# Graph network on one core: local rows of the convolutions in the tables, bias terms in PSUM

**Profile.** The page is one execution under the profiler, slowest core; times in us unless marked ns, Lnnn a source line. Parts: engine busy times, 40 slices in busy tenths (PEclk is TensorE's granted clock), DMA queues, the critical chain, the costliest instruction groups (busy, mean ns, idle before and its releaser), DMA issues. The chain is left out here.

```text
span 2610.8 us, 42520 instructions
## 1 busy us (share of the span) xinstructions
PE 1832.8 (70%) x9807; PEld 1553.8 (60%) x9807; DVE 1780.9 (68%) x6794; ACT 1253.9 (48%) x3555; POOL 1815.3 (70%) x1778
## 2 busy tenths in 40 slices
PE   5888898288888897999999946665555544444443
PEld 5766776177777775888888845554555422323332
DVE  6999999177777775899999957665666633333332
ACT  6999999133343343777777734433434311010100
POOL 7777677777777775744444167776777677777777
PEclk9999999599999998999999966766676655555555
DMA  9999997255555554555555466664545422222221
GB/s 220 250 289 294 355 337 266 81 171 180 189 179 192 185 178 149 168 201 198 191 188 190 141 188 200 209 197 150 163 150 155 147 79 78 78 79 78 73 82 52
DMA packets 293032, 453.74 MB, mean 174 GB/s; under 512 B 49248, under 2 KB 187262, under 8 KB 292788
## 3 DMA queue, kind: packets, MB, share of 16 engines
q1 hardware_dynamic: 227778, 363.33, 43.6%
q0 software_dynamic: 59648, 85.12, 11.6%
q10 hardware_dynamic: 5362, 2.57, 0.4%
HBM read 275.70 MB, written 193.30 MB: 180 GB/s over the span
## 5 line engine op out<-in xcount | busy, mean ns | idle before, releaser
L1299 PE MATMUL c_t_ps<-ident,state 128*128 128x128 f32 x588 | 250.1, 425 | 553.1 <-DMA state<-h_table,slot_idx 433.9
L1246 DVE TENSOR_TENSOR_SCAN c_agg_t<-joins,c_agg_t,c_t_ps 128x128 f32<-128x128 uint8 x585 | 278.3, 476 | 521.1 <-PE c_t_ps L1301 516.4
L1188 POOL DMA_INDIRECT state<-h_table,slot_idx x392 | 420.3, 1072 | 139.5 <-issue 94.2
L1299 PEld LDWEIGHTS c_t_ps<-ident,state 128*128 128x128 f32 x588 | 113.4, 193 | 640.9 <-DMA state<-h_table,slot_idx 511.8
L834 PE MATMUL r_y_ps<-w,r_ht_masked 128*128 128x256 f32 x1568 | 392.5, 395 | 56.9 <-DVE r_msg L764 56.7
L1279 ACT ACTIVATE c_shift<-gb,isd_col 128x128 f32<-128x128 f32 x588 | 179.9, 387 | 444.1 <-DVE c_res L1254 435.3
L1102 PE MATMUL r_y_ps<-w,r_ht_masked 128*128 128x256 f32 x1568 | 373.0, 381 | 0.3 <-DVE r_msg L1009 0.3
L923 POOL DMA_INDIRECT r_src_p<-px_table,state_idx x196 | 200.5, 1023 | 228.6 <-PE r_t_ps L1112 189.3
L834 PEld LDWEIGHTS r_y_ps<-w,r_ht_masked 128*128 128x128 f32 x1568 | 295.4, 199 | 97.7 <-issue 63.1
L1308 PE MATMUL c_p_ps<-gw,c_agg_t 128*128 128x128 f32 x1176 | 343.0, 392 | 5.0 <-DVE c_out_h L1264 4.7
L1102 PEld LDWEIGHTS r_y_ps<-w,r_ht_masked 128*128 128x128 f32 x1568 | 284.4, 191 | 31.2 <-issue 0.4
(11 more groups left out here) (132 smaller groups left out, 4372.5 us busy)
## 6 DMA issues: line engine op xcount, KB each, us to landing
px_table<-x_ring SPq DMA_DIRECT2D x98, 512.0 KB, 10.9
c_edge<-in_edge SPq DMA_DIRECT2D x84, 448.0 KB
x_ring<-in_x SPq DMA_DIRECT2D x98, 256.0 KB
result<-res_ring SPq DMA_DIRECT2D x98, 256.0 KB
h_table<-h_ring SPq DMA_DIRECT2D x98, 256.0 KB
r_dst_bc<-dst_f SPq DMA_DIRECT2D x56, 448.0 KB, 7.3
r_pair_bc<-pairs SPq DMA_DIRECT2D x56, 448.0 KB
px_table<-r_pair SPq DMA_DIRECT2D x28, 896.0 KB, 4.7
```

What stands on the lines that cost most here:

```text
L1188: pool.indirect_dma_start(state[:, n, :], None, source[:, :], bass.IndirectOffsetOnAxis(ap=idx[:, n:n + 1], axis=0), bounds_check=EP - 1, ...
L1246: nc.vector.tensor_tensor_scan(along(agg_t[:, s, :], n), along(self.joins[:, n * P:(n + 1) * P], n), along(t_ps[s][:, 0:P], n), agg_t[:, p ...
L1299: nc.tensor.matmul(t_ps[s][:, 0:P], state[:, n, :], self.ident[:, :], start=True, stop=False, is_transpose=True)
```

**Timings so far.**

- Time, median of three: 2616.19 us
- The profiled execution: its own time / its span: 2612.5 us / 2610.8 us
- Granted TensorE clock, mean: 0.802
- Busy: PE / PEld / DVE / ACT / POOL: 70% / 60% / 68% / 48% / 70%
- First to last start of the gathers of layer 3: 1509.1 to 1775.8 us
- First to last start of the gathers of layers 4 and 5: 1787.5 to 2595.9 us
- First to last start of the scatters of layer 5: 2088.9 to 2607.5 us

**Reference program.**

```python
def _graph_conv(h, edge_fea, src, dst, inv_sqrt_deg, W, b, residual, act):
    m = h[src] + edge_fea
    agg = jax.ops.segment_sum(m, dst, num_segments=h.shape[0])
    rst = agg @ W + b
    rst = rst * inv_sqrt_deg
    if residual: rst = rst + h
    if act:      rst = jax.nn.relu(rst)
    return rst
# three times: (residual, act) = (True, True), (True, True), (False, False)
```

**Modification.** The tables of layers 3 and 4 grow from EP to 2·EP rows. Behind the output rows each layer stores its local rows (the `state` group after bias and ReLU), in slot order. The index of an edge without a slot becomes EP plus its own position, so every gather reads all 128 rows, without a bound. The bias of the local rows and the per-tile bias term (`shift`) are written by ScalarE to PSUM instead of SBUF; `shift` is kept for four tiles, and the fold into `res` is done in parts of 4 and 3 tiles. The rings of `t_ps` and `p_ps` go from 4 banks to 3, and that of `agg_t` from 4 to 7.

```diff
-PS = 4
+PS = 3
+PART = 4
...
-        self.h3_table = dram("h3_table", [EP, P])
-        self.h4_table = dram("h4_table", [EP, P])
+        self.h3_table = dram("h3_table", [2 * EP, P])
+        self.h4_table = dram("h4_table", [2 * EP, P])
...
+                pool.iota(own_i[:, :].rearrange("p (g k) -> p g k", k=U), pattern=[[P * U, TILES // U], [1, U]],
+                          base=EP, channel_multiplier=U).then_inc(own_ready, 1)
...
-                        nc.vector.tensor_scalar(slot_f[:, :], row_f[:, :], SKIP - float(NP), None, ALU.add).then_inc(pick, 1)
+                        nc.vector.tensor_scalar(slot_f[:, :], row_f[:, :], -float(NP), None, ALU.add)
+                        nc.vector.tensor_copy(own_f[:, :], own_i[:, :]).then_inc(pick, 1)
...
+                        nc.vector.tensor_tensor(slot_f[:, :], slot_f[:, :], own_f[:, :], ALU.subtract).then_inc(pick, 1)
+                        nc.vector.tensor_tensor(slot_f[:, :], slot_f[:, :], is_slot[:, :], ALU.mult).then_inc(pick, 1)
+                        nc.vector.tensor_tensor(self.slot_idx[:, :], slot_f[:, :], own_f[:, :], ALU.add)
...
-            shift = sb("shift", [P, RING, P])
-            agg_t = sb("agg_t", [P, PS, P])
+            agg_t = sb("agg_t", [P, U, P])
...
+            shift_ps = ctx.enter_context(nc.psum_tensor(f"c{layer}_shift_ps", [P, PART, P], F32))
+            bias_ps = ctx.enter_context(nc.psum_tensor(f"c{layer}_bias_ps", [P, 512], F32))
...
-                    if layer == 3:
-                        pool.indirect_dma_start(state[:, n, :], None, source[:, :],
-                                                bass.IndirectOffsetOnAxis(ap=idx[:, n:n + 1], axis=0)).then_inc(gathered[n % RING], 16)
-                    else:
-
-                        pool.indirect_dma_start(state[:, n, :], None, source[:, :],
-                                                bass.IndirectOffsetOnAxis(ap=idx[:, n:n + 1], axis=0),
-                                                bounds_check=EP - 1, oob_is_err=False).then_inc(gathered[n % RING], 16)
+                    pool.indirect_dma_start(state[:, n, :], None, source[:, :],
+                                            bass.IndirectOffsetOnAxis(ap=idx[:, n:n + 1], axis=0)).then_inc(gathered[n % RING], 16)
...
                     sp.dma_start(slot_rows(target, g), half(out_h, g)).then_inc(out_stored[g % 2], 16)
+                    sp.wait_ge(local_relu, g + 1)
+                    wait_for(sp, local_stored[g % 2], 16 * (g // 2))
+                    sp.dma_start(slot_rows(target, GROUPS + g), state[:, U * g:U * g + U, :].rearrange("p k c -> p (k c)")
+                                 ).then_inc(local_stored[g % 2], 16)
...
                         sp.wait_ge(out_stored[hf], 16 * TURNS)
+                        sp.wait_ge(local_stored[hf], 16 * TURNS)
...
-                        wait_for(v, p_done, n - PS + 1)
+                        wait_for(v, p_done, n - U + 1)
...
-                        nc.vector.tensor_tensor(half(res, g), half(res, g), half(shift, g), ALU.add).then_inc(res_set, 1)
+                    n = at(t, FOLD)
+                    if n is not None and n % U in (0, PART):
+
+                        r, size = n % RING, PART if n % U == 0 else U - PART
+                        v.wait_ge(res_loaded[n // U % 2], 16 * (n // RING) + 16)
+                        v.wait_ge(shift_set, n + size)
+                        nc.vector.tensor_tensor(res[:, r:r + size, :], res[:, r:r + size, :], shift_ps[:, 0:size, :],
+                                                ALU.add).then_inc(res_set, 1)
...
-                        nc.vector.tensor_tensor(own, own, bias[:, None, :].broadcast_to([P, U, P]), ALU.add).then_inc(local_set, 1)
+                        nc.vector.tensor_tensor(own, own, bias_ps[:, None, 0:P].broadcast_to([P, U, P]), ALU.add).then_inc(local_set, 1)
...
+                if not last_layer:
+                    nc.scalar.activation(bias_ps[:, 0:P], bias[:, :], ACT.Copy).then_inc(bias_kept, 1)
...
-                    n = at(t, 0)
-                    if n is not None:
-                        wait_for(act, res_set, n // U - 1)
-                        nc.scalar.activation(shift[:, n % RING, :], bias[:, :], ACT.Copy,
+                    n = at(t, SHIFT)
+                    if n is not None:
+                        wait_for(act, res_set, part_of(n))
+                        nc.scalar.activation(shift_ps[:, n % U % PART, :], bias[:, :], ACT.Copy,
```

More of the change, by code:

```diff
@@ L875, in relational_second @@
             row_f = sb("row_f", [P, TILES])
+            own_i = sb("own_i", [P, TILES], I32)
+            own_f = sb("own_f", [P, TILES])
+            own_ready = sem("own_ready")
             is_slot = sb("is_slot", [P, TILES])
@@ L969, in _ @@
                             v.wait_ge(late_got[r], 16 * ((LATE - 1 - r) // RING + 1))
+                        v.wait_ge(own_ready, 1)
                         nc.vector.tensor_scalar(is_slot[:, :], self.state_idx[:, :], float(2 * NP), None, ALU.is_ge)
@@ L973, in _ @@
                         nc.vector.tensor_copy(self.row_idx[:, :], row_f[:, :])
-                        nc.vector.tensor_scalar(slot_f[:, :], row_f[:, :], SKIP - float(NP), None, ALU.add).then_inc(pick, 1)
+                        nc.vector.tensor_scalar(slot_f[:, :], row_f[:, :], -float(NP), None, ALU.add)
+                        nc.vector.tensor_copy(own_f[:, :], own_i[:, :]).then_inc(pick, 1)
                         v.wait_ge(pick, 2)
-                        nc.vector.scalar_tensor_tensor(out=self.slot_idx[:, :], in0=is_slot[:, :], scalar=-SKIP, in1=slot_f[:, :],
-                                                       op0=ALU.mult, op1=ALU.add)
+                        nc.vector.tensor_tensor(slot_f[:, :], slot_f[:, :], own_f[:, :], ALU.subtract).then_inc(pick, 1)
+                        v.wait_ge(pick, 3)
+                        nc.vector.tensor_tensor(slot_f[:, :], slot_f[:, :], is_slot[:, :], ALU.mult).then_inc(pick, 1)
+                        v.wait_ge(pick, 4)
+                        nc.vector.tensor_tensor(self.slot_idx[:, :], slot_f[:, :], own_f[:, :], ALU.add)
                     n = at(t, CARRY)
@@ L1142, in conv @@
             out_stored = [sem(f"out_stored{i}") for i in range(2)]
+            local_stored = [sem(f"local_stored{i}") for i in range(2)]
             joins_loaded = [sem(f"joins_loaded{i}") for i in range(2)]
-            t_done, agg_set, p_done, out_set, out_relu, local_set, local_relu, shift_set, res_set = (
+            t_done, agg_set, p_done, out_set, out_relu, local_set, local_relu, shift_set, res_set, bias_kept = (
                 sem("t_done"), sem("agg_set"), sem("p_done"), sem("out"),
-                sem("out_relu"), sem("local"), sem("local_relu"), sem("shift"), sem("res_set"))
+                sem("out_relu"), sem("local"), sem("local_relu"), sem("shift"), sem("res_set"),
+                sem("bias_kept"))
             ctx.callback(self.free, sems)
@@ L1152, in conv @@
             idx = self.row_idx if layer == 3 else self.slot_idx
-            residual = {3: self.h2_table[NP:NP + EP, :], 4: self.h3_table, 5: self.x2_slots}[layer]
+            residual = {3: self.h2_table[NP:NP + EP, :], 4: self.h3_table[0:EP, :], 5: self.x2_slots}[layer]
             w, bias = self.gw[layer - 3], self.gb[layer - 3]
-            T, SCAN, W, OUT = 3, 4, 6, 8
+            T, SCAN, SHIFT, W, OUT = 3, 4, 3, 6, 8
             FOLD = OUT - 1
@@ L1167, in half_at, with part_of @@
                 return n // U if n is not None and n % U == 0 else None
+            def part_of(n):
+                return 2 * (n // U) + (n % U >= PART)
             def half(t, g):
@@ L1237, in _ @@
                     if n is not None:
-                        s, prev = n % PS, (n - 1) % PS
+                        s, a, prev = n % PS, n % U, (n - 1) % U
                         end = P - 1 if (n - 1) % 2 == 0 else 0
@@ L1243, in _ @@
                             v.wait_ge(joins_loaded[n // U % 2], 16 * (n // RING) + 16)
-                        wait_for(v, p_done, n - PS + 1)
+                        wait_for(v, p_done, n - U + 1)
                         wait_for(v, agg_set, n)
-                        nc.vector.tensor_tensor_scan(along(agg_t[:, s, :], n), along(self.joins[:, n * P:(n + 1) * P], n),
+                        nc.vector.tensor_tensor_scan(along(agg_t[:, a, :], n), along(self.joins[:, n * P:(n + 1) * P], n),
                                                      along(t_ps[s][:, 0:P], n), agg_t[:, prev, end:end + 1] if n else 0.0,
                                                      ALU.mult, ALU.add).then_inc(agg_set, 1)
[L1249 to L1253, removed]
-                        nc.vector.tensor_tensor(half(res, g), half(res, g), half(shift, g), ALU.add).then_inc(res_set, 1)
+                    n = at(t, FOLD)
[5 more added lines that the diff above has]
+                                                ALU.add).then_inc(res_set, 1)
                     n = at(t, OUT)
```

(15 more changed lines are left out.)

**Outcome.** New time over old: 0.9699, so faster.

The kernel after the change takes 2537.82 us (median of four, 2536.69 to 2540.1), the kernel before 2616.8 us beside it: the ratio is 0.9699, 95% interval 0.9683 to 0.9716, or 79 us less. The profiled execution has a span of 2536.4 us, against 2610.8 us before: 74.4 us less, since the profiled execution of the kernel before took 2612.5 us, 4 us under its median.

What follows compares the result with a forecast made beforehand. GpSimd's indirect DMA issues were taken to bound the convolutions. Savings of 50, 23 and 15 us, together 88 us, less about 5 us for stores and some 10 us of other issues, left about 73 us: 2543 us, range 2528 to 2575.

Steps and rivals of the forecast that it cites:

- GpSimd bounds the convolutions: All three convolutions: GpSimd issues indirect DMAs one after another, 0.30 us between them, so the length of one issue counts.
- Shorter issues, 88 us in three terms: Layers 3 to 5: without bound and collisions, gathers of layers 4 and 5, layer 3's gathers and scatters save 88 us.
- The 50 us for the gathers of layers 4 and 5: Layers 4 and 5: 392 gathers shorten from 1.072 to 0.944 us each, saving 50 us.
- Layer 3's 23 us: Layer 3: 196 unbounded gathers shorten from 1.063 to 0.944 us each, saving 23 us.
- the scatters' 15 us: Scatters, which keep their bound: 196 shorten from 1.081 to 1.005 us each, saving 15 us.
- About 5 us for the local rows' stores at the ends of layers: End of layers 3 and 4: storing the local rows costs about 5 us, by estimate.
- Some 10 us of issues that start or end a layer or are still held up: Convolution layers: issues at a layer's start or end, or still held up, take some 10 us off the gain.
- If a PSUM operand did not end the collisions, about 2590 us would remain: VectorE's two long adds: should a PSUM operand leave gathers colliding with them, the time would be about 2590 us.
- VectorE does not become the bound, and DMA traffic does not: VectorE, 0.92 us a gather, stays under 1.24 us; a 204 GB/s DMA ceiling, about 2680 us, was given little chance.

**Why the prediction came out right, and which of its steps missed.**

The prediction was 2543 us (2528 to 2575), the measurement 2537.82 us, a ratio of 0.9699 (0.9683 to 0.9716). The main cause of the gain is that GpSimd, which issues one indirect DMA after another all through the three convolutions, is no longer held up by VectorE's two long adds, the fold of the bias terms into `res` and the bias add on the local rows: with their bias terms in PSUM and the fold split, but neither local rows in the tables nor gathers without a bound, the kernel took 2550.29 us, 65 of the 79 us. The absent bound brings 20 us (with the bound put back on the gathers of layers 4 and 5 the kernel took 2557.76 us), and the local rows cost some 6 us, which is what 65 and 20 us are above 79.

- **GpSimd bounds the convolutions: right.** 0.30 us lie between two issues before and after, and the time follows the length of an issue: 82.9 us less busy time in the gathers and scatters, 74.4 us less span.
- **Shorter issues, 88 us in three terms: near; one size was off, and what it is made of was misread.** Measured were 82.9 us. The 50 us for the gathers of layers 4 and 5 counted on 944 ns each; they take 958 ns in the mean and the term came to 45 us, because a gather that follows a scatter takes 0.97 us. The prediction gave this difference, 1072 ns in the mean against 944 ns at the median of layer 3's unbounded gathers, as what the bound does; but layer 3's mean was 1063 ns without a bound. The bound measured 0.05 us an issue, 20 of the 45 us; the other 25 us are gathers of layers 4 and 5 that started inside an add. As the change takes both away, the sum did not suffer. Layer 3's 23 us and the scatters' 15 us came out as forecast.
- **About 5 us for the local rows' stores at the ends of layers: right in size, shown in part.** The breaks between the layers grew by 2.0 and 3.4 us. Two kernels that both have the bound and the PSUM operands, one with and one without local rows, differ by 2.8 us there; the rest stays open.
- **"Some 10 us of issues that start or end a layer or are still held up": wrong as a mechanism.** No issue is held up. What stood in its place is 2.9 us by which layer 3 began later, at 1512.0 instead of 1509.1 us. Variants of this kernel began it at 1509.9 to 1514.1 us, the one that differs from the kernel before only in the split of the fold at 1513.7 us, so that start is not the change's to explain. That these 10 us were too much and the 88 us 5 us too much is why the total came so near: that part is luck.
- **"If a PSUM operand did not end the collisions, about 2590 us would remain": wrong, since the split of the fold was not costed.** With the bias terms moved back to SBUF and the fold split the kernel took 2572.14 us; with the fold in one piece as well 2602.31 us, 12 us above the figure. The split alone, on the kernel before, took 33 us off (2585.76 us against 2618.58 us). In it 51 issues start in a fold instead of 66, and each loses 0.22 instead of 0.52 us in the mean.
- **VectorE does not become the bound, and DMA traffic does not: right.** VectorE is busy 62 to 63 of 80 us, and the DMA engines move 274 GB/s at a share of 0.87 in layer 3 (204 at 0.68 before), so 204 GB/s was no ceiling. The margin shrank: one more step like that from 1.36 to 1.25 us an issue would by estimate bring the DMA share of layer 3 from 0.87 to about 0.95.

The parts do not simply add up in the way the change lists them. Of the 64 us of collisions, the split taken first removes about half and the place of the operand the rest: 2602 - 2572 = 30 us for the split, 2572 - 2538 = 34 us for the place (the kernel before took 2615 to 2619 us beside these runs). Taken the other way round the split may be worth nothing: a whole fold with its operand in PSUM was not run, but the bias add, which was never cut, lengthens none of the 41 issues that start in it once its operand lies there. The local rows and unbounded gathers alone, with the collisions left, gain 16 us; the 20 us of the bound, less 3 us of longer breaks and 4 us more of collisions, make 13 us, and the 3 us between are within the spread of runs (2599.22 to 2607.17 us).

**What to carry to other kernels.**

Where GpSimd issues indirect DMAs back to back, look at the maximum beside the median of their length, and at what VectorE runs when a long one starts: here an add of two SBUF operands held an issue for about the rest of its own length (1.59 instead of 0.94 us), and one operand in PSUM took that away without shortening the add. Where PSUM is short, cut such an add in two: for one of the two adds this alone took 33 of 64 us. Indices that always lie in the table make the bound superfluous, which was worth 0.05 us an issue here, where the added traffic had room (a DMA share of 0.87).

**What the runs showed that was not expected.**

**Only the start of an issue is open to a collision.** An add with both operands in SBUF that starts 0.29 us after a gather does not lengthen it (0.94 us), and 74 such issues in the kernel before sum to 0.0 us; with the bias terms back in SBUF even a gather with an add 0.04 us behind it took 0.94 us. A gather that starts inside an add ends 0.83 us after it, as if the first 0.11 us of its 0.94 us ran before it waits. The Trainium skill ("SBUF — State Buffer", section "Summary: rules for kernel authors") says that whichever of the two starts second is blocked until the first has finished. Here that holds for the issue on GpSimd alone: with the bias terms in SBUF all 56 bias adds took 1.076 to 1.089 us, also the 47 of them that started during an issue.

**A gather behind a scatter is longer.** At the start of layer 5 after the change, gathers are back to back and take 0.94 us; from the first scatter on the two alternate, and a gather takes 0.97 us:

```profile
2036.83 0.94 POOL L1202 DMA_INDIRECT state<-h_table,slot_idx  x1 [0.30 <-issue]
2038.24 1.01 POOL L1207 DMA_INDIRECT result<-c_out_h,end_idx  x1 [0.47 <-DVE c_out_h L1284]
2039.56 0.97 POOL L1202 DMA_INDIRECT state<-h_table,slot_idx  x1 [0.30 <-issue]
```

Bounded gathers show the same step, 0.99 to 1.00 us alone and 1.02 us behind a scatter. Over the 196 gathers of layer 5 it costs 5 us. What makes it was not tried.
